# First chunk of a mixture of experts: edge reordered, first operands in 256 KB pieces, zeros multiplied until they are there

**Trace summary.** The page is one execution under the profiler, slowest core; times in us unless marked ns, Lnnn a source line. Parts: engine busy times, 40 slices in busy tenths (PEclk is TensorE's granted clock), DMA queues, the critical chain, the costliest instruction groups (busy, mean ns, idle before and its releaser), DMA issues.

```text
span 1631.5 us, 18916 instructions
## 1 busy us (share of the span) xinstructions
PE 1604.5 (98%) x7120; PEld 1328.8 (81%) x7120; DVE 1202.6 (74%) x1618; ACT 800.3 (49%) x882; POOL 1096.4 (67%) x323
## 2 busy tenths in 40 slices
PE   7999999969999999999999999999999999999999
PEld 6888888858888888888888888888888888888887
DVE  6888888887667779876687798766667869566651
ACT  5566656645555555555555564555556323122210
POOL 5777888968888888988888888888888402020000
PEclk9999999989999999999999999999999999999999
DMA  6888988777667655755685547659756695334320
GB/s 249 269 245 251 355 265 268 253 229 248 213 251 276 214 193 194 253 205 187 241 300 201 189 170 266 208 200 293 275 184 198 192 223 144 102 85 116 91 65 2
DMA packets 114412, 341.16 MB, mean 209 GB/s; under 512 B 9360, under 2 KB 77072, under 8 KB 77328
## 3 DMA queue, kind: packets, MB, share of 16 engines
q1 hardware_dynamic: 111728, 321.06, 58.5%
q0 software_dynamic: 2592, 18.88, 6.0%
HBM read 273.81 MB, written 71.34 MB: 212 GB/s over the span
## 4 chain that ended last, share of the span: by engine, by line
PE 94%; DVE 3%; issue 2%; DMA 0%; ACT 0%; POOL 0%; SPq 0%; DVEq 0%
PE bank_b L786 17%; PE bank_b L790 17%; PE bank_b L788 17%; PE bank_e L786 9%; PE bank_e L790 9%; PE bank_e L788 9%; PE bank_a L786 5%; PE bank_a L790 5%; PE bank_a L788 5%; DVE gated L1029 1%; DVE left_low L971 1%; PE bank_b L843 1%; PE bank_b L845 1%; DVE x_raw L966 0%; DMA raw<-we 0%
## 5 line engine op out<-in xcount | busy, mean ns | idle before, releaser
L522 POOL TENSOR_TENSOR right_low<-raw,right_high 128x2048 fp32r<-128x2048 f32 (+1 forms) x251 | 967.3, 3874 | 318.6 <-ACT right_high L599 318.2
L786 PE MATMUL bank_b<-right_high,left_high 128*128 128x512 f32 x1280 | 498.4, 389 | 0.0
L788 PE MATMUL bank_b<-right_low,left_high 128*128 128x512 f32 x1280 | 498.1, 389 | 0.0
L790 PE MATMUL bank_b<-right_high,left_low 128*128 128x512 f32 x1280 | 498.0, 389 | 0.0
L599 ACT ACTIVATE right_high<-raw 128x2048 fp32r<-128x2048 f32 (+1 forms) x239 | 401.2, 1695 | 54.9 <-PE bank_e L790 43.9
L790 PEld LDWEIGHTS bank_b<-right_high,left_low 128*128 128x128 f32 x1280 | 240.3, 188 | 50.0
L788 PEld LDWEIGHTS bank_b<-right_low,left_high 128*128 128x128 f32 x1280 | 240.3, 188 | 49.7
L786 PEld LDWEIGHTS bank_b<-right_high,left_high 128*128 128x128 f32 x1280 | 240.3, 188 | 49.7
L1029 DVE SCALAR_TENSOR_TENSOR gated<-bank_a,gate,gated 128x512 f32<-128x512 f32 x384 | 256.9, 742 | 2.1 <-ACT bank_a L648 1.8
L786 PE MATMUL bank_e<-right_high,left_high 128*128 128x512 f32 x640 | 250.8, 392 | 5.7 <-DVE gated L1029 5.7
L788 PE MATMUL bank_e<-right_low,left_high 128*128 128x512 f32 x640 | 250.2, 391 | 0.0
(11 more groups left out here) (70 smaller groups left out, 1427.7 us busy)
## 6 DMA issues: line engine op xcount, KB each, us to landing
raw<-spare SPq DMA_DIRECT2D x96, 1024.0 KB, 4.8
raw<-we SPq DMA_DIRECT2D x93, 1024.0 KB, 5.3
blocks<-gated SPq DMA_DIRECT2D x32, 1024.0 KB, 8.7
x_raw<-blocks SPq DMA_DIRECT2D x256, 128.0 KB, 2.8
spare<-x_raw SPq DMA_DIRECT2D x18, 1024.0 KB, 6.0
spare<-raw SPq DMA_DIRECT2D x11, 1024.0 KB, 7.0
raw<-wt SPq DMA_DIRECT2D x32, 256.0 KB, 6.0
raw<-we POOLq DMA_DIRECT2D x7, 1024.0 KB, 8.3
```

The source lines that it names most:

```text
L522: nc.gpsimd.tensor_tensor(right_low[b][:, k, :], slots[slot(m)][:, k, :], right_high[b][:, k, :].bitcast(F32), ALU.subtract).then_inc(low_ ...
L786: nc.tensor.matmul(bank[:, :], lhs_high[:, k, :], right_high[b][:, k, :], start=opens and k == 0, stop=False, skip_group_check=not opens)
L788: nc.tensor.matmul(bank[:, :], lhs_high[:, k, :], right_low[b][:, k, :], start=False, stop=False, skip_group_check=not opens)
L790: last = nc.tensor.matmul(bank[:, :], lhs_low[:, k, :], right_high[b][:, k, :], start=False, stop=k == KQ - 1, skip_group_check=not opens)
```

**Old kernel.**

- median of 3 runs: 1634.06 us (1633.46 to 1634.49)
- profiled execution: its time, its span: 1633.24 us, 1631.5 us
- TensorE busy: 1604.5 us, 98% of the span
- VectorE, ScalarE, GpSimd busy: 74%, 49%, 67%
- chain that ended last: TensorE, VectorE, issue: 94%, 3%, 2%
- a matmul of 512 columns, start to start, in long stretches: 0.23 us
- first matmul starts: 9.70 us
- `gate_parts` of the second chunk starts: 359.59 us

**Computes.**

```python
# x: 2048 x 1024; We: 8 experts x 1024 x 1024; Wg: 4 tasks x 8 experts x 1024
# Wt1: 4 x 512 x 1024; Wt2: 4 x 512; all float32
expert_out = relu(einsum('bd,ehd->bhe', x, We))
gate = softmax(einsum('bd,ted->bet', x, Wg), axis=1)
gated = einsum('bhe,bet->bht', expert_out, gate)
h1 = relu(einsum('bht,tkh->bkt', gated, Wt1))
out = einsum('bkt,tk->bt', h1, Wt2)
```

**Modification.** Three things are changed. The first left quarter (A11) and the first right one (W11) come in six pieces of 256 KB, issued alternately from the queues of SyncE and ScalarE, and split piece by piece, the low parts on VectorE. TensorE multiplies zeros 16 times before its first operands. At the edge from the first chunk to the second, VectorE makes the sums of x and the left low parts in another order and place, GpSimd takes the low parts of S2 and S3 over from VectorE, and ScalarE makes the high parts in another order, S1 to S4 last, directly before the high part of T2.

```diff
@@ -35,15 +35,21 @@
 C11, C22, C12, C21 = range(4)
 RING = 4
 
+IDLE_MATMULS = 16
+
 
 QUARTERS = 4
 OF_W11, OF_W21, OF_W12, OF_W22, OF_T2, OF_T3, OF_NEXT_W21 = range(7)
 PLACE = {W11: OF_W11, T1: OF_W12, W22: OF_W22, T2: OF_T2, T3: OF_T3}
+
+LEFT, RIGHT = range(2)
+FIRST_PIECES = ((LEFT, 0), (RIGHT, 0), (RIGHT, 1), (LEFT, 1), (RIGHT, 2), (RIGHT, 3))
+FIRST_FOR_K = tuple(FIRST_PIECES.index((RIGHT, k)) + 1 for k in range(4))
 LEFT_OF_QUARTER = ((A11, A21), (A12, A22), (A11, A21), (A12, A22))
 
-LEFT_ORDER = ((A11, A21, A12, A22, S1, S2, S4, S3),) + (tuple(range(7)),) * 3
-LOW_BY_POOL = ((S3,), (A22, S4), (A22, S4), (A22, S4))
-LOW_BY_DVE = ((A11, A21, A12, A22, S1, S2, S4),) + ((A11, A12, S1, S2, S3),) * 3
+LEFT_ORDER = ((A21, A12, A22, S1, S2, S4, S3), (A11, A12, A22, S1, S2, S3, S4)) + (tuple(range(7)),) * 2
+LOW_BY_POOL = ((S3,), (A22, S2, S3, S4), (A22, S4), (A22, S4))
+LOW_BY_DVE = ((A21, A12, A22, S1, S2, S4), (A11, A12, S1)) + ((A11, A12, S1, S2, S3),) * 2
 
 
 def mmoe_kernel(nc, x, we, wg, wt1, wt2, out):
@@ -119,8 +125,10 @@
         tower_banks = [*bank_b[0], *bank_a, *bank_e, *bank_b[1]]
 
         raw_in = {b: sem(f"raw_in{b}") for b in (*range(RING), OF_NEXT_W21)}
-        half_in = sem("half_in")
-        x0_in = [sem(f"x0_in{q}") for q in range(4)]
+        first_in = {piece: sem(f"first_in{piece[0]}{piece[1]}") for piece in FIRST_PIECES}
+        first_high_made = sem("first_high_made")
+        first_low_made = sem("first_low_made")
+        x0_in = {q: sem(f"x0_in{q}") for q in range(1, 4)}
         x_in = [sem(f"x_in{kh}") for kh in range(2)]
         wg_in = sem("wg_in")
         wt2_in = sem("wt2_in")
@@ -206,11 +214,11 @@
         came, heads, lows, lows_by_dve = {}, [0], [0], [0]
         loads = dict.fromkeys(raw_in, 0)
         for m in range(RIGHTS):
-            if not summed(m):
+            if m and not summed(m):
                 loads[slot(m)] += 16 if m < EXPERT_RIGHTS else P // B * 16
                 came[m] = loads[slot(m)]
-            heads.append(heads[m] + high_pieces(m))
-            lows.append(lows[m] + (0 if low_on_dve(m) else pieces(m)))
+            heads.append(heads[m] + (high_pieces(m) if m else 0))
+            lows.append(lows[m] + (pieces(m) if m and not low_on_dve(m) else 0))
             lows_by_dve.append(lows_by_dve[m] + low_on_dve(m))
 
         def opens(S, k):
@@ -278,8 +286,24 @@
         def wait_seen(engine, S, k, h):
             engine.wait_ge(bank_read, relus[S, k, h])
 
+        def first_piece(of, at):
+            tile, some = (gated[:, 0, :, 0:HALF_ROWS], 2) if of == LEFT else (raw[0][:, :, :], 1)
+            high, low = (left_high[A11], left_low[A11]) if of == LEFT else (right_high[0], right_low[0])
+            k = slice(at * some, (at + 1) * some)
+            return tile[:, k, :], high[:, k, :], low[:, k, :]
+
+        def first_piece_in(engine, of, at):
+            tile = first_piece(of, at)[0]
+            if of == LEFT:
+                source = x[0, :, at * 2:at * 2 + 2, 0:HALF_ROWS]
+            else:
+                source = we[0, :, at:at + 1, :]
+            engine.dma_start(tile, source).then_inc(first_in[of, at], 16)
+
         def wait_low(engine, m, piece=None):
-            if low_on_dve(m):
+            if m == OF_W11:
+                engine.wait_ge(first_low_made, len(FIRST_PIECES))
+            elif low_on_dve(m):
                 engine.wait_ge(low_by_dve, lows_by_dve[m + 1])
             else:
                 engine.wait_ge(low_made, lows[m + 1] if piece is None else lows[m] + piece + 1)
@@ -305,13 +329,7 @@
                 return we_rows[at * P:(at + 1) * P, kh * KQ * N:(kh + 1) * KQ * N]
 
             def first_load(o):
-                quarter = we_quarter(0, o)
-                if o == OF_W11:
-                    some = KQ * N // 2
-                    sp.dma_start(flat(raw[o])[:, 0:some], quarter[:, 0:some]).then_inc(half_in, 16)
-                    sp.dma_start(flat(raw[o])[:, some:], quarter[:, some:]).then_inc(raw_in[o], 16)
-                else:
-                    sp.dma_start(flat(raw[o]), quarter).then_inc(raw_in[o], 16)
+                sp.dma_start(flat(raw[o]), we_quarter(0, o)).then_inc(raw_in[o], 16)
 
             def load(m):
                 b = slot(m)
@@ -384,11 +402,11 @@
                 if S >= 0 and S % PAIRS == PAIRS - 1:
                     gated_to_dram(S, i)
 
-            load_x0(0, 0)
-            first_load(OF_W11)
+            for of, at in FIRST_PIECES[0::2]:
+                first_piece_in(sp, of, at)
             load_x0(0, 1)
+            first_load(OF_W21)
             load_x0(1, 0)
-            first_load(OF_W21)
             load_x0(1, 1)
             first_load(OF_W12)
             sp.dma_start(wg_raw, wg).then_inc(wg_in, 16)
@@ -545,7 +563,7 @@
                                max_dma_last_dim=KQ * N * 4
                                ).then_inc(spare_sum[j], 16)
 
-            for m in range(FIRST):
+            for m in range(1, FIRST):
                 right_lows(m)
             add_w12(1, T1)
             right_lows(operand(1, W11))
@@ -572,6 +590,9 @@
                 if S < ALL_STEPS and S % STEPS == 0:
                     if m == operand(S, T2):
                         left_lows(S // STEPS, A22)
+                        if S == STEPS:
+                            left_lows(1, S2)
+                            left_lows(1, S3)
                     if m == operand(S, T3):
                         left_lows(S // STEPS, S4)
                 right_lows(m)
@@ -590,9 +611,7 @@
                     act.wait_ge(job_done, used(m - RING))
                 for piece in range(high_pieces(m)):
                     k = slice(piece * some, (piece + 1) * some)
-                    if m == 0 and piece == 0:
-                        act.wait_ge(half_in, 16)
-                    elif summed(m):
+                    if summed(m):
                         wait_sum(act, *step_of(m))
                     else:
                         act.wait_ge(raw_in[slot(m)], came[m])
@@ -601,9 +620,9 @@
 
             def w11_negative(S):
                 m = operand(S, W11)
-                act.wait_ge(raw_in[slot(m)], came[m])
+                if S:
+                    act.wait_ge(raw_in[slot(m)], came[m])
                 if S == 0:
-                    act.wait_ge(half_in, 16)
                     to = slots[OF_T2]
                 else:
                     to = slots[PLACE[T1]]
@@ -640,7 +659,7 @@
                 elif c:
                     act.wait_ge(x_in[0 if j == A11 else 1], c * 16)
                 else:
-                    act.wait_ge(x0_in[{A11: 0, A21: 1, A12: 2, A22: 3}[j]], 16)
+                    act.wait_ge(x0_in[{A21: 1, A12: 2, A22: 3}[j]], 16)
                 nc.scalar.activation(left_high[left_of(j)][:, :, :], x_blocks(c)[j], ACT.Copy
                                      ).then_inc(left_high_made, 1)
 
@@ -707,11 +726,15 @@
                 first_relu(C22, 1)
                 right_highs(operand(1, T2))
 
-            left_highs(0, A11)
-            right_highs(OF_W11)
+            for of, at in FIRST_PIECES[1::2]:
+                first_piece_in(act, of, at)
+            for of, at in FIRST_PIECES:
+                whole, high_part, _ = first_piece(of, at)
+                act.wait_ge(first_in[of, at], 16)
+                nc.scalar.activation(high_part, whole, ACT.Copy).then_inc(first_high_made, 1)
             left_highs(0, A21)
+            right_highs(OF_W21)
             left_highs(0, A12)
-            right_highs(OF_W21)
             left_highs(0, A22)
             right_highs(OF_W12)
             act.wait_ge(wg_in, 16)
@@ -759,16 +782,19 @@
                     right_highs(at + 5)
                 else:
                     right_highs(at + 5)
-                    for j in range(1, 5):
-                        next_left(S, j)
+                    next_left(S, A12)
                 for h in range(2):
                     act.wait_ge(c12_added, step(S, h))
                     relu_of(bank_e[h])
-                next_left(S, 5)
+                if S >= STEPS:
+                    next_left(S, 5)
                 for h in range(2):
                     act.wait_ge(job_done, job(S, 6, h))
                     relu_of(bank_b[S % 2][h])
                 next_left(S, 6)
+                if S < STEPS:
+                    for j in SUMS:
+                        next_left(S, j)
                 right_highs(at + 6)
             for g in range(JOBS - PRODUCTS):
                 gt_highs(g + PRODUCTS)
@@ -798,13 +824,17 @@
                         wait_low(pe, m, k // some)
                 return wait_piece
 
+            def wait_first_piece(k):
+                pe.wait_ge(first_low_made, FIRST_FOR_K[k])
+
             def first_quarter(o, i, bank):
                 j = LEFT_OF_QUARTER[o][i // 2]
                 rows = slice(i % 2 * P, (i % 2 + 1) * P)
-                if o < 2 and i % 2 == 0:
+                if o < 2 and i % 2 == 0 and j != A11:
```

(34 more changed lines are left out.)

**Forecast.** TensorE's waits at the opening and at the edge between the first two chunks were taken to set the time: 1634.1 - 3.0 + 3.4, given as about 1634.3, taken as 1634.0 us, range 1628.5 to 1638.5 us.

**After the run.** Run time stayed within half a per cent, up by 0.15%.

The kernel after the change takes 1635.73 us (median of 15 runs, 1634.31 to 1638.85), the kernel before 1633.46 us in the same comparison (15 runs, 1631.93 to 1634.78). The ratio is 1.0015, 95% interval 1.0009 to 1.0022: slower by 0.15%, about 2.4 us. The profiled execution took 1636.84 us (span 1635.0 us), against 1633.24 us (span 1631.5 us) before, so the two traces are 3.5 us apart, a little more than the medians.

The account below looks back on a forecast made before the run.

Parts of the forecast that it names:

- the balance: Whole kernel: opening gains 3.0 us, edge loses 3.4 us, taken as 1634.0 us; within 0.2% had chance 0.48.
- the opening: Kernel start: TensorE gains nearly 5 us, of which 3 us are left after a stall before the gate's logits.
- The chain at the edge: First to second chunk: S4's low part ends near 363.0 us, behind T2's; the gate's partial products wait for it.
- The size of the edge: First to second chunk: gate's partial products begin at about 363.0 us instead of 359.6, a loss of 3.4 us.
- The parts that concern TensorE alone: Opening: first real matmul at about 7.7 us; zeros take over 2.6 us of lower clock; together nearly 5 us.
- The stall before the logits: Opening: TensorE stalls because VectorE's copies of the gate's partial sums, at 38.05 us, move by 1 to 2 us at most.
- VectorE behind GpSimd: Edge: S1 ready at about 335.4 us as before, S2 has to pass GpSimd's A22 (338.8), S3 ends at 340.0.

**Why the prediction was wrong.**

**The outcome.** The prediction was 1634.0 us, no change to speak of, from 1634.06 us, as the balance of 3 us gained in the opening and 3.4 us lost at the edge, shaded a little towards the gain. (The sum 1634.1 - 3.0 + 3.4 is 1634.5 us, not the 1634.3 us that stand in the prediction; this is not what made it wrong.) The kernel became slower, by 0.15% (ratio 1.0015, interval 1.0009 to 1.0022): 1635.73 us against 1633.46 us. The time lay within the stated range of 1628.5 to 1638.5 us; the balance was on the wrong side.

**The main cause of the slowdown is the new order at the edge between the first two chunks.** With the new edge alone the kernel took 1637.03 us, ratio 1.0019 (1.0010 to 1.0028); with the new opening alone 1631.90 us, ratio 0.9994 (0.9985 to 1.0004). By the ratios that is a loss of 3.1 us and a gain of 1.0 us, together 2.1 us, and the whole change loses 2.4 us. The loss comes about because the gate's partial products wait for the left low part of S4, which under the new order is the last of all and is made behind T2's low part. In the trace the edge takes 35.4 us instead of 30.8, from TensorE's last matmul into bank_a to the gate's logits, and the rest of the run takes the same time in both (1262.4 and 1262.3 us).

**The chain at the edge: right.** The prediction said that the gate's partial products wait for the left low part of S4, which now stands behind VectorE's weighing of both banks, S4's sum, S4's and T2's high parts on ScalarE and T2's low part on GpSimd, and that they would begin at about 363.0 us instead of 359.6. They began at 362.36 us. Two small changes tell it from its rival, that the longer first wait of the edge (8.4 us instead of 5.3) is what costs. With T2's high part made ahead of S4's the first wait grew further, to 12.5 us, the second fell from 8.1 to 1.5 us, and the kernel took 1631.32 us (ratio 0.9988, 0.9979 to 0.9997); with S4's low part made ahead of T2's, and the first wait left at 8.5 us, it took 1632.08 us (ratio 0.9991, 0.9981 to 1.0001), and the second wait fell from 8.1 to 2.3 us. Either takes the loss away.

**The size of the edge: right within what the runs can tell.** It was put at 3.4 us and is 3.1 us by the ratio of the edge alone (1.6 to 4.6). In the trace the edge takes 4.6 us longer, counted from TensorE's arrival: the start of the gate's partial products moved by 2.8 us (3.4 were forecast) although TensorE came 1.0 us earlier, and they then took 7.7 us instead of 6.8, since more of them fell into a stretch of the lower clock. The prediction had no term for this 0.8 us.

**The step that failed: the opening was sized at a gain of 3 us and gives about 1 us** (1.0 us by the ratio, at most 2.5 by its interval; 2.2 by the medians). The parts that concern TensorE alone came nearly as predicted. The first real matmul ran at 7.64 us (7.7 were forecast) and at the higher clock, and the gate's partial products began 3.8 us earlier, where 2.0 us of start and 2.6 us of clock had been counted. The stall before the logits, for VectorE's copies, was also foreseen, and took 1.1 us; but the copies moved by 0.6 us, from 38.05 to 37.47 us, and not by 1 to 2. Two things were not foreseen.

- Behind that stall the clock fell to its lower level, 1.2 GHz, from 40.8 to 44.1 us; eight matmuls took 3.4 us instead of 1.8. This is a matter of luck: with the same opening and another edge, four other traces have the stall (0.9 to 1.2 us) and no fall of the clock there. It is not the whole miss either, for with the opening alone the clock stayed up in the trace and the gain was still short of 3 us.
- What TensorE gains is taken back in part wherever another engine is behind. With the opening alone it had the logits 3.2 us earlier, waited 0.5 us for a low part of GpSimd at 65.39 us, came to the edge 2.4 us earlier and left it 1.65 us earlier. The low part of GpSimd that holds up VectorE's sums at the edge had begun only 1.4 us earlier than before (327.75 instead of 329.17 us). With the pieces but without the zeros TensorE came to the edge 1.9 us earlier and left it 0.16 us later; there this low part began 1.7 us later than before, at 330.83 us, and VectorE's sums stood longer behind it. The prediction took the 3 us off the end as if the edge moved with TensorE, although it had itself worked out the edge from VectorE and GpSimd.

The zeros show how little TensorE's own pace decides in the opening. With the old edge and the pieces but without the zeros the partial products begin 1.2 us later than with them, the logits at 37.70 us instead of 37.69, and the kernel takes 1632.75 us instead of 1631.90, with the same ratio of 0.9994 to the kernel before.

**VectorE behind GpSimd: right in its end, not on its way.** The prediction let S1's sum end 1.1 us after GpSimd's operation in progress, at 335.4 us, S2's behind GpSimd's next one, and S3's at 340.0. In the trace S1's sum stood behind both operations of GpSimd, for 8.7 us, to 337.2; the other two took 1.2 us each, and the three ended at 339.6. So the time was met although VectorE did not get its turn between the two. VectorE's waiting for GpSimd is also why the exchange of the two high parts on ScalarE brought 4.4 us and not the 6.5 to 8 that were expected of it: T2's low part on GpSimd now fell onto S1's on VectorE, which then took 5.12 us instead of 1.21. The Trainium skill has this in "SBUF — State Buffer", section "Who interferes with whom": VectorE with two SBUF inputs contends with a GpSimd instruction that reads SBUF. The trace agrees; the weighing, which reads a PSUM bank and one tensor in SBUF, takes 5.35 us for eight whether GpSimd is at work (from 351.68 us before the change) or idle (from 345.92 us after it).

**What stays open.** The removal of a wait at the edge brings less than the logits gain, as the next limit is near. When the gate no longer waited for S4 at all, the logits came 7.8 us earlier, but from there to the end the kernel took 7.5 us longer, and in all 1634.96 us (ratio 1.0006, 0.9996 to 1.0015). Waits of TensorE for 4.9 us and 1.5 us at the lower clock are part of this, and behind them VectorE waits for the stores of `gated`, 6.5 us for the last one. With S4's low part made ahead of T2's VectorE waits 6.3 us for the same store, and TensorE 1.6 us further on. That these stores are the cause is read from the traces; no run moved them. The remaining 1.1 us in the first case are not explained. With S4's low part first the trace is 7.0 us shorter than after the change and the median only 3.7; this is not explained either.

**What to carry to other kernels.**

When work of a slower engine is moved to an idle one, follow the order of the receiving engine as well: S4's low part was ready to be made at 353.6 us and stood for 6.3 us behind an operand that nobody needed yet, on an engine that had just been idle for 11 us. A wait "for all" behind such a list is a wait for its last entry, so the list's order is part of the critical path, even where the consumer doesn't read that entry. And a gain of TensorE at the start of a kernel is kept only as far as the engines that it next waits for gain as well.

**What the runs showed of the hardware.**

The moment at which the clock rises can differ between runs of the same code, and this moves a run by more than a microsecond. With the same opening code, the first real matmuls ran 0.43 us apart 13 times in the kernel before and 7 times in the kernel with the new edge alone; timelines of these two, where the pace changes:

```profile
14.95 0.63 PE L786 MATMUL bank_a<-right_high,left_high 128*128 128x512 f32 x1
15.38 0.44 PE L788 MATMUL bank_a<-right_low,left_high 128*128 128x512 f32 x1
```

```profile
12.31 0.60 PE L792 MATMUL bank_a<-right_high,left_high 128*128 128x512 f32 x1
12.73 0.41 PE L794 MATMUL bank_a<-right_low,left_high 128*128 128x512 f32 x1
```

The gate's partial products of the first chunk then began at 34.26 and 32.95 us. So 1.3 us of the difference between two single traces can be this alone. The Trainium skill, "TensorE: Matmul & The Clock Gate", section "What's actually happening", says that the window that decides on the clock runs freely and doesn't start anew with the kernel; these two traces agree with it, but don't show it by themselves.

The clock can also fall behind a short stall: 1.1 us of idle time followed by eight products with a 32-column operand (1.0 us) was followed by 3.4 us at the lower level in one trace of five.

VectorE and GpSimd hold each other up on SBUF, and change over at the borders of instructions. In the kernel before, GpSimd's low part of S4 took 3.34 us, about 1 us more than the 2.39 us of the one before it, where VectorE's operation (1.2 us by itself) came between; VectorE's own had stood until GpSimd's 4.58 us before it were over:

```profile
346.47 5.29 DVE L971 TENSOR_TENSOR left_low<-x_raw,left_high 128x1024 fp32r<-128x1024 f32 x1
...
343.75 2.39 POOL L515 TENSOR_TENSOR left_low<-x_raw,left_high 128x1024 fp32r<-128x1024 f32 x1 [9.42 <-ACT left_high L644]
...
350.64 3.34 POOL L515 TENSOR_TENSOR left_low<-x_raw,left_high 128x1024 fp32r<-128x1024 f32 x1
```

But VectorE isn't let in at every such border. After the change S1's sum took 8.7 us instead of 6.3, as it stood behind two operations of GpSimd in a row, the right low part from 328.57 us and A22's low part from 333.13 us, and ended 1.1 us after the second. With the new edge alone the same sum took 8.7 us in the same way.
